# Four 64x64 products per token block in the y product of a recurrent stage, and segment sums two to a tile

### Which function is being tuned?

```python
A_c = (A * dt2) in chunks                      # (b, chunk, 32, head)
L = jnp.exp(_segsum(A_c))                      # decay between two tokens of a chunk
M = Gm * L                                     # Gm = C B^T of the chunk
y = einsum('bcijh,bcjhp->bcihp', M, hid_c) + Yoff + D * hid
yg = y * silu(gate)
normed = norm_w * (yg * rsqrt(mean(yg * yg) + EPS))
return normed @ out_proj_w.T
```

### Which lines change?

The y product is split by rows of 64 tokens. `mb` keeps, for each 64 rows, only a 64-column block, since the other half of its rows was zero; each of the eight 128x64 by 128x128 products of a tile becomes two 64x64 products of 64 columns, at the four positions of the array. The upper and lower 64 tokens go to two neighbouring PSUM banks (3 and 4), and the gate multiplication reads both. With bank 4 taken, the segment sums of the later three blocks use bank 5 alone, and they are made two groups to a tile over the first four tiles of a block, one group before the y product and one after the gate's projection. The waits for the transposed tile and for M are put before the last of the four output products. In the hunk for ScalarE, `last` is the flag of the last body of a block; the first and last bodies are unrolled.

```diff
+        y_pair = ctx.enter_context(nc.psum_tensor("bank34", [P, 2, 512], F32))
+        bank += [y_pair[:, i, :] for i in range(2)]
...
-        mb = carve(2 * HT * 4 * P).rearrange("p (s t h i) -> p s t h i", s=2, t=HT, h=4)
+        mb = carve(2 * HT * 4 * HD).rearrange("p (s t h i) -> p s t h i", s=2, t=HT, h=4)
...
+        def segment_bank(blk_no, w):
+
+            return bank[4 + w % 2] if blk_no == 0 else bank[5]
...
-                    sp_.dma_start(mb[32 * r:32 * r + 32, q, :, :, 32 * r:32 * r + 32], mc[q][32 * r:32 * r + 32, :, :, :])\
+                    sp_.dma_start(mb[32 * r:32 * r + 32, q, :, :, 32 * (r % 2):32 * (r % 2) + 32], mc[q][32 * r:32 * r + 32, :, :, :])\
...
-            def exps(blk_no):
-
-                if blk_no >= 2:
+            def exp_of(blk_no, w):
+
+                if blk_no >= 2 and w == 0:
                     act.wait_ge(m_decay, 8 * (blk_no - 1))
-                for w in range(8):
-                    act.wait_ge(seg_done, 8 * blk_no + w + 1)
-                    act.activation(decays[blk_no % 2][:, :, :, 4 * w:4 * w + 4],
-                                   bank[4 + w % 2][:, :].rearrange("p (i t h) -> p t h i", i=4, t=HT), ACT.Exp).then_inc(exp_done, 1)
+                act.wait_ge(seg_done, 8 * blk_no + w + 1)
+                act.activation(decays[blk_no % 2][:, :, :, 4 * w:4 * w + 4],
+                               segment_bank(blk_no, w)[:, :].rearrange("p (i t h) -> p t h i", i=4, t=HT), ACT.Exp).then_inc(exp_done, 1)
...
                     silu_gate(n, s)
                     if not (isinstance(n, int) and n == 0):
                         square(n - 1, s + 1)
+                    prepare = isinstance(j, int) and not last and (half, blk) != (1, 1)
+                    if prepare:
+                        exp_of(2 * half + blk + 1, 2 * s)
                     if more:
                         silu_hidden(n + 1)
-                    if s == 1 and isinstance(j, int) and not last and (half, blk) != (1, 1):
-                        exps(2 * half + blk + 1)
+                    if prepare:
+                        exp_of(2 * half + blk + 1, 2 * s + 1)
...
-                dve.tensor_tensor(yg[s % 2], bank[3][:, :], sg[s % 2], ALU.mult).then_inc(yg_ready, 1)
+                by_half = "p (t r i) -> p t r i"
+                dve.tensor_tensor(yg[s % 2].rearrange(by_half, t=HT, r=2),
+                                  y_pair[:, :, 0:HALF // 2].rearrange("p r (t i) -> p t r i", t=HT),
+                                  sg[s % 2].rearrange(by_half, t=HT, r=2), ALU.mult).then_inc(yg_ready, 1)
...
-                    pe.wait_ge(hT_ready, n + 1)
-                    pe.wait_ge(placed[s // 2], 64 * (j + half * NJ + 1))
+                    prepare = isinstance(j, int) and not last_body and (half, blk) != (1, 1)
+                    if prepare:
+                        segment(2 * half + blk + 1, 2 * s)
                     for t in range(HT):
-                        for h in range(2):
-                            last = pe.matmul(bank[3][HD * h:HD * h + HD, t * P:(t + 1) * P], hT[s % 2][:, t, HD * h:HD * h + HD],
-                                             mb[:, s // 2, t, 2 * (s % 2) + h, :], start=True, stop=True, skip_group_check=True)
+                        for r in range(2):
+                            for h in range(2):
+                                rows, cols = slice(HD * r, HD * r + HD), slice(HD * h, HD * h + HD)
+                                last = pe.matmul(y_pair[cols, r, t * HD:(t + 1) * HD], hT[s % 2][rows, t, cols],
+                                                 mb[rows, s // 2, t, 2 * (s % 2) + h, :], start=True, stop=True, skip_group_check=True,
+                                                 tile_position=(HD * r, HD * h))
                     last.then_inc(y_done, 1)
-                    if s == 1 and isinstance(j, int) and not last_body and (half, blk) != (1, 1):
-                        segments(2 * half + blk + 1)
                     if more:
                         pe.wait_ge(sg_ready, n + 1)
                         project(1, s + 1, half + 1 if over else half, gate_done)
+                    if prepare:
+                        segment(2 * half + blk + 1, 2 * s + 1)
...
+            def project_out(c, n, s, waits_of_y=None):
...
                 for t in range(HT):
+                    if waits_of_y and t == HT - 1:
+                        waits_of_y()
```

More of the change, by code:

```diff
@@ L59, in sem @@
             return ctx.enter_context(nc.semaphore(name))
-        bank = [ctx.enter_context(nc.psum_tensor(f"bank{i}", [P, 512], F32)) for i in range(8)]
+        bank = [ctx.enter_context(nc.psum_tensor(f"bank{i}", [P, 512], F32)) for i in range(3)]
+        y_pair = ctx.enter_context(nc.psum_tensor("bank34", [P, 2, 512], F32))
+        bank += [y_pair[:, i, :] for i in range(2)]
+        bank += [ctx.enter_context(nc.psum_tensor(f"bank{i}", [P, 512], F32)) for i in range(5, 8)]
         ident = sb("ident", [P, P])
@@ L632, in _ @@
             bc_first_tap(0, 1)
-            exps(0)
+            for w in range(8):
+                exp_of(0, w)
             for g in range(GROUPS + 1):
@@ L1216, in _, with segment @@
             last.then_inc(sc_done, 1)
-            def segments(blk_no):
+            def segment(blk_no, w):
                 toks, heads = slice((blk_no // 2) * HT, (blk_no // 2 + 1) * HT), slice((blk_no % 2) * HB, (blk_no % 2 + 1) * HB)
[L1221 to L1230, removed]
+                m = 8 * blk_no + w
+                if blk_no > 0:
+                    pe.wait_ge(exp_done, m)
+                elif m >= 2:
+                    pe.wait_ge(exp_done, m - 1)
+                for i in range(4):
+                    dst = segment_bank(blk_no, w)[:, i * P:(i + 1) * P].rearrange("p (t h) -> p t h", t=HT)
+                    for part in range(3):
+                        pe.matmul(dst, window[:, 4 * w + i, :], adt3[:, part, toks, heads], start=(part == 0), stop=False)
+                    last = pe.matmul(dst, reached[:, 4 * w + i, :], log_parts[:, toks, heads], start=False, stop=True)
+                last.then_inc(seg_done, 1)
             def expert_up(t):
@@ L1290, in _ @@
                     pe.wait_ge(parts_ready, 1)
-                    segments(0)
+                    for w in range(8):
+                        segment(0, w)
                     expert_turn(0)
@@ L1327, in body, with turned_and_placed @@
                     last.then_inc(t_done, 1)
+                    def turned_and_placed():
+                        pe.wait_ge(hT_ready, n + 1)
+                        pe.wait_ge(placed[s // 2], 64 * (j + half * NJ + 1))
                     if isinstance(j, int) and c == 0:
                         if half == 1:
-                            project_out(CT - 1, n - 1, 3)
+                            project_out(CT - 1, n - 1, 3, turned_and_placed)
+                        else:
+                            turned_and_placed()
                     else:
@@ L1335, in body @@
                             zero_sums()
-                        project_out(c - 1, n - 1, s - 1)
-                    pe.wait_ge(hT_ready, n + 1)
-                    pe.wait_ge(placed[s // 2], 64 * (j + half * NJ + 1))
+                        project_out(c - 1, n - 1, s - 1, turned_and_placed)
+                    prepare = isinstance(j, int) and not last_body and (half, blk) != (1, 1)
+                    if prepare:
+                        segment(2 * half + blk + 1, 2 * s)
                     for t in range(HT):
-                        for h in range(2):
-                            last = pe.matmul(bank[3][HD * h:HD * h + HD, t * P:(t + 1) * P], hT[s % 2][:, t, HD * h:HD * h + HD],
-                                             mb[:, s // 2, t, 2 * (s % 2) + h, :], start=True, stop=True, skip_group_check=True)
+                        for r in range(2):
[4 more added lines that the diff above has]
+                                                 tile_position=(HD * r, HD * h))
                     last.then_inc(y_done, 1)
-                    if s == 1 and isinstance(j, int) and not last_body and (half, blk) != (1, 1):
-                        segments(2 * half + blk + 1)
                     if more:
@@ L1348, in body @@
                         project(1, s + 1, half + 1 if over else half, gate_done)
-            def project_out(c, n, s):
+                    if prepare:
+                        segment(2 * half + blk + 1, 2 * s + 1)
+            def project_out(c, n, s, waits_of_y=None):
                 pe.wait_ge(yg_ready, n + 1)
```

### What does the profiler show before the change?

One profiled execution on the slowest core, in us unless ns is written; L12 is line 12 of the kernel. 1 busy time (PEld: TensorE's weight loads), 2 busy tenths in 40 slices (PEclk: granted clock), 3 DMA queues, 4 the chain that ended last, 5 costly groups with the idle time before them and its releaser, 6 DMA issues.

```text
span 866.6 us, 14837 instructions
## 1 busy us (share of the span) xinstructions
PE 730.6 (84%) x5406; PEld 485.2 (56%) x5407; DVE 605.2 (70%) x874; ACT 349.1 (40%) x623; POOL 363.3 (42%) x290
## 2 busy tenths in 40 slices
PE   2358988599999899999999999956669987969875
PEld 2155555376666666667666666645446655646453
DVE  5989899447777477774777777767645765684853
ACT  1356766364434543445344344344133331421310
POOL 3420044446777366765767677510031141131320
PEclk9789999799999999999999999987879998998977
DMA  7910000313333133331333333140000000000000
GB/s 226 355 26 25 25 25 1 59 35 67 73 67 68 38 62 64 70 73 38 67 67 61 67 69 73 37 146 1 1 1 1 2 1 13 1 1 13 2 13 12
DMA packets 120120, 44.30 MB, mean 51 GB/s; under 512 B 72833, under 2 KB 118145, under 8 KB 119809
## 3 DMA queue, kind: packets, MB, share of 16 engines
q1 hardware_dynamic: 120064, 43.53, 20.4%
HBM read 34.08 MB, written 1.05 MB: 41 GB/s over the span
## 4 chain that ended last, share of the span: by engine, by line
PE 63%; DVE 21%; issue 6%; ACT 4%; POOL 3%; SPq 1%; DMA 1%; DVEq 0%; POOLq 0%; ACTq 0%
PE bank L1201 27%; PE bank L1354 11%; PE bank L1341 7%; DVE area L934 6%; PE bank L1473 3%; PE bank L1463 3%; PE bank L1326 3%; DVE wt L820 2%; PE bank L1421 2%; DVE area L1112 2%; DVE area L1095 2%; PE bank L1454 1%; PE bank L1228 1%; PE bank L1437 1%; DVE reached L1084 1%
## 5 line engine op out<-in xcount | busy, mean ns | idle before, releaser
L934 DVE SCALAR_TENSOR_TENSOR area<-bank,conv_w_sb,area 128x510 f32<-128x510 f32 (+2 forms) x288 | 213.4, 743 | 28.7 <-DVE area L934 7.5
L1201 PE MATMUL bank<-xh,wt 128*128 128x512 f16 x640 | 209.1, 383 | 7.4 <-DVE area L934 5.6
L418 POOL TENSOR_TENSOR wt<-wring,w_scale 128x512 f16<-128x512 f32 x72 | 76.2, 1059 | 188.7 <-PE bank L1201 174.3
L1201 PE MATMUL bank<-xl,wt 128*128 128x512 f16 x320 | 122.0, 381 | 0.0
L1354 PE MATMUL bank<-big,area 128*128 128x256 f32 (+1 forms) x512 | 121.2, 380 | 0.8 <-DVE area L980 0.8
L1201 PEld LDWEIGHTS bank<-xh,wt 128*128 128x128 f16 x640 | 62.6, 98 | 95.8 <-issue 27.3
L820 DVE SCALAR_TENSOR_TENSOR wt<-wring,wt 128x512 f16<-128x512 f32 x72 | 87.7, 1219 | 30.0 <-POOL wt L418 30.0
L463 POOL TENSOR_TENSOR ssq<-ssq,area 128x512 f32<-128x512 f32 x64 | 82.6, 1291 | 44.1 <-ACT area L668 44.1
L1354 PEld LDWEIGHTS bank<-big,area 128*128 128x128 f32 x512 | 92.4, 190 | 11.2 <-DVE area L980 1.0
L967 DVE COPY area<-bank 128x512 f32<-128x512 f32 x64 | 43.8, 685 | 78.5 <-PE bank L1326 78.5
L662 ACT ACTIVATE area<-area 128x512 f32<-128x512 f32 x64 | 40.3, 630 | 131.1 <-DVE area L934 131.1
(11 more groups left out here) (209 smaller groups left out, 1286.8 us busy)
## 6 DMA issues: line engine op xcount, KB each, us to landing
wring<-w_in_dram SPq DMA_DIRECT2D x144, 128.0 KB, 2.3
area<-area SPq DMA_DIRECT2D x128, 64.0 KB, 2.2
big<-w_out_dram SPq DMA_DIRECT2D x1, 4096.0 KB, 21.1
x_sb<-x_dram SPq DMA_DIRECT2D x2, 512.0 KB, 4.7
window<-window_dram SPq DMA_DIRECT2D x1, 1024.0 KB, 8.6
reached<-reached_dram SPq DMA_DIRECT2D x1, 1024.0 KB, 9.9
big<-w_gate_dram SPq DMA_DIRECT2D x1, 1024.0 KB, 5.1
big<-w_up_dram SPq DMA_DIRECT2D x1, 1024.0 KB, 7.3
```

The source lines that it names most:

```text
L418: pool.tensor_tensor(wt16[:, slot, 0, :, :, :].rearrange("p a k c -> p (a k c)"), wring[:, raw_slot, :, :, :].rearrange("p a k c -> p (a k ...
L934: ins = dve.scalar_tensor_tensor(d[:, :, k:SEQ], s[:, :, 0:SEQ - k], w(TAPS - 1 - k), d[:, :, k:SEQ], ALU.mult, ALU.add)
L1201: last = pe.matmul(dst, left(a, k), right(b, k), start=(k == 0 and i == 0), stop=(k == KE - 1 and i == 2))
```

### How long did it take before?

| | |
|---|---|
| median of 3 runs | 869.31 us (868.99 to 869.52) |
| profiled execution | 868.38 us, span 866.6 us |
| busy share of the span | PE 84%, VectorE 70%, GpSimd 42%, ScalarE 40% |
| first and last y product | 167.7 and 570.8 us |
| y product (L1341), recorded weight loads and matmuls | 1024 and 1024, 16 each to a tile |
| share of the chain that ended last | L1201 27%, L1354 11%, L1341 7% |
| ScalarE in a tile: L653, L658, L668, L662 | 778, 588, 628, 630 ns |
| one segment stop, first to last matmul | from 280.52 to 289.77 us |

### Faster or slower?

Change in run time: +1.2%.

The changed kernel takes 878.94 us (877.03 to 880.31, 4 runs) against 869.15 us for the kernel before, run beside it: a ratio of 1.0117 (95% interval 1.0088 to 1.0146). It is slower by 1.2%.

The account below looks back on a forecast made before the run. The prediction took TensorE to bound the recurrent stage, with ScalarE setting the 12 tiles with segment sums. From 869.3 us it took off 15 for y and added 6 for the segment sums: 860 us, range 838 to 889.

Parts of the forecast that it names:

- the 12 tiles with segment sums become ScalarE's, at 8.9 us each: Recurrent stage, segment sums spread two to a tile: ScalarE needs 8.9 us a tile, more than TensorE's 7.5, and sets it.
- this gives back only 6 us: Tiles with segment sums: 107 us when ScalarE sets them, against about 101 us before, so 6 us is lost.
- four table changes: ScalarE, each of the 12 tiles with segment sums: Exp and Silu alternate, costing 4 x 1.28 us in table changes.
- y falls to 0.75 us: The y product on TensorE, per tile: from 1.03 us to 0.75 us, taken between about 0.5 and 1.0 us.
- the way to slower that was named: The y product: 32 weight loads pass serially at about 53 ns, y takes 1.7 us, kernel near 910 us; slower: chance 0.36.
- y's saving lies wholly on the path, 15 us: Recurrent stage, TensorE: 0.28 us saved in each of 52 tiles without segment sums shortens the kernel by 15 us.

### Why was the prediction wrong?

The main cause of the slower kernel is ScalarE's change of function table. Spread over the tiles, the Exps of the segment sums alternate with the Silus of the recurrent stage, and the stage has 57 table loads of 1.28 us where it had 6. With the changed kernel as it is, but Silu in place of Exp, so that no table changes, it took 848.16 us instead of 878.94 us: 30.8 us. The new y product is not the cause: with the segment sums put back in one stop and y kept as changed, the kernel took 857.17 us, 1.3% faster than before.

- **That the 12 tiles with segment sums become ScalarE's, at 8.9 us each: right.** The second and third tile of each group of four took 8.85 or 8.86 us, with four loads each and no idle time on ScalarE; the first took 8.74 or 9.42 us. Without the loads such a tile took 7.28 us, set by TensorE. The Trainium skill, "ScalarE: Activation LUTs", section "What ACT_TABLE_LOAD costs", gives 1283 ns for a load and a drain of about 1380 ns beside it, 2.66 us in all for a switch. The trace agrees on the load, 1.28 us, and not on the drain: one Exp ends at 290.60, the load for the next function runs from 290.61, and the Silu behind it starts at 291.90.
- **That this gives back only 6 us: wrong, and the step that failed is the count of table loads, "four table changes" in each of 12 tiles.** That counts 48; the trace has 57, and the heads of the loops were put at nothing. After each of the three stretches of segment sums, in both passes of the loop that follows, the pass begins with a load ahead of the first tap, which needed none before, and one ahead of Silu. Nine of these loads were not in the count, and they fall where they hurt: the first tap opens the convolution's chain, and the next gate projection waits for Silu. TensorE stood still 2.70 us at the head of each first pass, and its granted clock was then 0.54 for 3.7 us, the 1.2 GHz level, so that two matmuls took 1.06 us instead of 0.59 us. The tiles with segment sums and the one behind them cost 13.6 us more than before, and the second passes 6.1 us: 19.7 us where 6 us were forecast. Of these the 12 tiles themselves cost about 4.6 us, near the 6 us of the forecast; the other 15.1 us fall at the heads of the loops.
- **What places loads at the head of a loop** the traces do not show; a sentence of the Trainium skill bears on it ("ScalarE activation tables: per-element evaluation and per-set limits", section "Table sets in the compiler and the runtime"): "The back end places the table loads per block". The first body now ends on the table of Exp and the loop's own end is on that of Silu, which before were the same. That all of these loads go when Exp goes is shown; that the differing tables are what places them stays open, since the loop heads were not changed by themselves.
- **That y falls to 0.75 us: mis-sized on the safe side.** It took 0.63 us, against 1.03 us. 32 weight loads of 64 columns in 0.63 us are 20 ns each, so they do not pass one after another at 53 ns, and the way to slower that was named, y at 1.7 us and 910 us in all, did not happen. The measured time lies inside the stated 838 to 889 us, but it came there by a way that the forecast did not name.
- **That y's saving lies wholly on the path, 15 us: wrong by half.** The step that failed is that nothing stands beside TensorE in an undisturbed tile. Of 0.40 us saved, 0.19 us arrived (248.7 to 240.6 us over 42 tiles). In one tile of two VectorE makes the low part of the next weights ahead of the copy of the transposes; in the kernel before that copy ended at 267.46, only 0.11 us ahead of the y product that reads it (267.57), so there was little room. Now the low part holds up TensorE in that tile and the projection in the next one. With the low part computed for 16 of its 512 columns only, and the segment sums in one stop, the new y product brought the tile from 5.88 to 5.52 us. How much of the loss comes from the wait for the copy, which now stands before the last output product and not behind it, was not measured.

The forecast was 869.3 - 15 + 6 = 860 us. With the measured terms it is 868.4 - 8.1 + 19.7 = 880.0 us for the two profiled executions, and the changed kernel's took 880.3 us (its median is 878.94).

### What carries over to other kernels?

Before spreading a side task over the main loop, ask whether it needs a function table of its own. Here, with y changed in all three kernels, the kernel took 857.17 us with the segment sums in one stop a block, 878.94 us with them spread, and 848.16 us with them spread and no change of table. (The 9.0 us between the first and the last are not the spread's alone, since the single stop still has six table loads.) Count the table loads from the trace of the new kernel, loop heads included: here the function run last before the loop and the one run last in it used different tables, and every pass of the three loops behind the segment sums began with two loads. And when one engine sets a period, look at how much room the next one has left before taking the whole saving into the sum.

### What was not expected of the hardware?

- Four 64x64 products side by side ran 32 weight loads and 32 matmuls in 0.63 us, faster than 16 and 16 of 128x64 in 1.03 us, though a single load is no shorter (135 against 136 ns). Each matmul streams 64 columns instead of 128; how much of the gain is that and how much the four positions was not parted.
- A VectorE operation on two operands in SBUF (128x16) took 0.17 us with GpSimd idle and 1.00 us beside a GpSimd product of 1.05 us that had just begun; at 512 columns it is 0.68 and 1.52 us. It looks as if VectorE's operation waits for GpSimd's to end; no run moved the one against the other to test it. In the kernel after, the low part of 0.68 us runs while GpSimd is idle, and that of 1.52 us begins just behind a GpSimd product.
- In each of the three blocks, TensorE's idle time of 2.70 us at the head of the first pass was followed by a granted clock at the 1.2 GHz level (0.54 from 316.2 to 319.9 us); after the 1.45 us at the head of the second pass it stayed at 1.00.
